# Splits and normalising passes taken off GpSimd and VectorE, and fp32 products from the state itself, in a fused four-layer graph kernel

**Trace summary.** How to read it: one execution, slowest core, us unless ns; L and a number is a source line. 1 busy time by engine, 2 the same in 40 slices (tenths; PEclk the granted TensorE clock), 3 DMA queues, 4 the chain that set the end, 5 groups by cost and what they waited for, 6 DMA issues and landing times.

```text
span 177.1 us, 2759 instructions; the slowest of 8 cores (175.3 to 177.1 us)
## 1 busy us (share of the span) xinstructions
PE 151.6 (86%) x889; PEld 123.2 (70%) x889; DVE 138.5 (78%) x426; ACT 108.2 (61%) x263; POOL 47.6 (27%) x62
## 2 busy tenths in 40 slices
PE   6959968785999999999999997889777956399992
PEld 2346735473988988899979996759656845385681
DVE  3764699999898757669898978896886779477794
ACT  2196793636074638669787874654817380879990
POOL 2478786974967201000000000000000000513000
PEclk9996999999699999999999999999999995589999
DMA  4799300000000000000000000000000000000035
GB/s 94 173 192 272 120 0 0 6 0 0 2 6 0 0 0 0 4 0 0 4 0 0 0 0 4 2 2 0 0 4 0 0 0 0 0 0 0 4 88 151
DMA packets 7226, 4.98 MB, mean 28 GB/s; under 512 B 811, under 2 KB 6316, under 8 KB 7212
## 3 DMA queue, kind: packets, MB, share of 16 engines
q1 hardware_dynamic: 7212, 4.81, 10.6%
HBM read 3.76 MB, written 1.05 MB: 27 GB/s over the span
## 4 chain that ended last, share of the span: by engine, by line
PE 49%; DVE 28%; ACT 13%; issue 3%; POOL 3%; DMA 2%; SPq 0%; DVEq 0%; POOLq 0%
PE bank L1043 8%; ACT z L884 7%; PE bank L1051 7%; PE bank L1045 7%; PE bank L1010 6%; PE bank L998 3%; PE bank L948 3%; DVE st L641 3%; DVE hL L741 3%; DVE xn L657 3%; PE bank L986 2%; DVE xin L799 2%; DMA xin<-in_x 2%; PE bank L1018 2%; DVE u L751 2%
## 5 line engine op out<-in xcount | busy, mean ns | idle before, releaser
L884 ACT ACTIVATE z<-bank,gb 128x256 f32<-128x256 f32 (+2 forms) x78 | 37.3, 527 | 26.8 <-PE bank L1051 26.4
L532 POOL TENSOR_TENSOR rs<-ve,half 128x4 f32<-128x4 f32 x16 | 17.6, 1104 | 26.6 <-DVE ve L652 26.6
L559 POOL MEMSET wh<- 128x4 f32 x4 | 0.4, 105 | 77.4 <-DVE e L728 77.4
L1043 PE MATMUL bank<-hH,WihH 128*128 128x256 f32 (+1 forms) x56 | 18.9, 349 | 1.8 <-ACT z L884 1.6
L1043 PE MATMUL bank<-hsH,WhhH 128*128 128x256 f32 (+1 forms) x56 | 15.9, 308 | 3.8 <-DVE hsH L733 3.8
L657 DVE TENSOR_SCALAR xn<-x,mv,rs 128x128 f32<-128x128 f32 x32 | 17.8, 616 | 1.6 <-POOL rs L532 1.6
L1045 PE MATMUL bank<-hH,WihL 128*128 128x256 f32 (+1 forms) x56 | 18.1, 333 | 0.0
L1051 PE MATMUL bank<-hL,WihH 128*128 128x256 f32 (+1 forms) x56 | 15.7, 339 | 2.0 <-DVE hL L741 1.9
L1045 PE MATMUL bank<-hsH,WhhL 128*128 128x256 f32 (+1 forms) x56 | 15.4, 299 | 0.0
L1043 PEld LDWEIGHTS bank<-hsH,WhhH 128*128 128x128 f32 x56 | 11.0, 197 | 4.7 <-issue 4.7
L868 ACT ACTIVATE z<-bank 128x384 f32<-128x384 f32 x16 | 7.7, 490 | 10.1 <-PE bank L998 10.0
(11 more groups left out here) (150 smaller groups left out, 401.8 us busy)
## 6 DMA issues: line engine op xcount, KB each, us to landing
xin<-in_x SPq DMA_DIRECT2D x8, 128.0 KB, 5.1
WihT<-in_wih_t SPq DMA_DIRECT2D x1, 1024.0 KB, 10.9
out<-xin SPq DMA_DIRECT2D x8, 128.0 KB, 1.9
WhhT<-in_whh_t SPq DMA_DIRECT2D x1, 768.0 KB, 9.4
mats<-in_sem_gcn_w SPq DMA_DIRECT2D x1, 320.0 KB, 8.3
graph_t<-in_graph SPq DMA_DIRECT2D x1, 256.0 KB, 4.8
rows_bc<-in_rows SPq DMA_DIRECT2D x1, 192.0 KB, 6.1
attW<-in_att_w SPq DMA_DIRECT2D x1, 64.0 KB, 7.4
```

The costliest lines, as they stand in the source:

```text
L532: g.tensor_tensor(rs[c][:, :], ve[c][:, 0, :], half[:, :], ALU.pow).then_inc(done, 1)
L884: return a(dst, src, ACT.Tanh, bias=gb[:, p - 1, which:which + 1], scale=(1.0 if which == G else 0.5) * (1.0 if p == 1 else 0.5))
L1043: mm_(dst, high[:, which * P:(which + 1) * P], xH, start=which in opens, stop=False, skip_group_check=True)
```

**Starting point.**

| What | Value |
|---|---|
| time, median of 3 runs | 180.52 us (180.16 to 180.58) |
| profiled execution | 178.81 us |
| span of its slowest core | 177.1 us (cores 175.3 to 177.1) |
| granted TensorE clock, mean of that core | 0.951 |
| TensorE busy | 151.6 us (86%), 889 matmuls |
| VectorE busy | 138.5 us (78%) |
| ScalarE busy | 108.2 us (61%) |
| GpSimd busy | 47.6 us (27%) |
| chain that ended last | PE 49%, DVE 28%, ACT 13%, POOL 3% |

**Computes.**

```python
def _lstm_last(Wih, Whh, bih, bhh, xs):          # xs [N, p, H]
    def step(carry, x_t):
        h, c = carry
        g = x_t @ Wih.T + h @ Whh.T + bias
        i, f, gg, o = jnp.split(g, 4, axis=-1)
        c = jax.nn.sigmoid(f) * c + jax.nn.sigmoid(i) * jnp.tanh(gg)
        h = jax.nn.sigmoid(o) * jnp.tanh(c)
        return ((h, c), None)
...
    h = jax.nn.relu(jnp.einsum('ts,bsh->bth', adj, x @ Wg0 + bg0))
    h = jax.nn.relu(jnp.einsum('ts,bsh->bth', adj, h @ Wg1 + bg1))
    for p in range(1, MAX_SKIP + 1):
        nw = Tv // p
        wins = h[:, :nw * p, :].reshape(Bv * nw, p, Hd)
        last = _lstm_last(Wih[p - 1], Whh[p - 1], bih[p - 1], bhh[p - 1], wins)
        idx = jnp.arange(nw) * p + (p - 1)
        h = h.at[:, idx, :].set(last.reshape(Bv, nw, Hd))
    return h
...
    h = jnp.maximum(_layernorm(x, axis=-1), 0.0)
    x = x + _L0_gnn_ref(h, adj, adj, ...)        # gated messages in, out and to itself
    h = jnp.maximum(_layernorm(x, axis=-1), 0.0)
    x = x + _L1_gnn_ref(h, L1_gnn_W, adj, L1_gnn_bias)
    h = jnp.maximum(_layernorm(x, axis=-1), 0.0)
    x = x + _L2_gnn_ref(h, adj, ...)             # the part above
    h = jnp.maximum(_layernorm(x, axis=-1), 0.0)
    x = x + _L3_gnn_ref(h, adj, L3_gnn_W, L3_gnn_a)   # graph attention
```

**Patch.**

- The states of LSTM layers two (its recurrence), three and four are no longer split. Their recurrences and the input products of layers three and four are one fp32 matmul for each gate, with the unsplit weight. The input products of layers three and four read the state where it lies, with a strided operand (every third or fourth element of a row). Only the inputs of layers one and two remain split (SPLIT). The steps H and L and the split weights of the rest fall away.
- The second and third norm are applied by ScalarE inside its ReLU, one pass for each graph; VectorE's xn falls away, and GpSimd makes the bias nb for all four norms.
- The self-loop term is added by VectorE (e, one pass for each graph) and no longer by GpSimd's e2 and s; the low half of h in layer two is made by VectorE.
- The tile tc has memory of its own, where it shared that of the input weights.
- The order of every engine's list is another one (all numbers of PLAN are replaced; they are left out here).

```diff
+SPLIT = (1, 2)
...
             if s:
-                pe += [at + "rH", at + "rig", at + "rfo"]
+                pe += [at + "rig", at + "rfo"]
...
-        if not (last and p == MAX_SKIP):
+        if last and p + 1 in SPLIT:
             dve += [at + "H", at + "L"]
...
-        "act": ["semH", "t0", "t1", "t2", "Wg0H", "W1H", "W2H", "U2H"],
-        "dve": ["warm", "half", "identb", "identr", "in0", "out0", "in1", "out1", "a_out", "a_in", "colsum", "ebH",
-                "maskb", "ebL", "W3H", "gb", "U4H", "gbO", "w2", "w2r", "w2b", "gbIF", "U3H", "w1", "W4H", "w1r"],
-        "pool": ["ones", "onesb", "zero", "ident", "sem0", "sem1", "dg", "semL", "r0", "r1", "Wg0L", "W2L", "U2L",
-                 "U4L", "W4L", "U3L", "W3L", "W1L"],
+        "pe": ["warm0", "colsum", "warm1"],
+        "act": ["t0", "t1", "semH", "t2", "Wg0H", "W2H", "W1H"],
+        "dve": ["half", "identr", "warm", "colsum", "ebH", "in0", "out0", "ebL", "out1", "maskb", "in1", "a_out",
+                "a_in", "gb", "gbIF", "w2", "w2r", "gbO", "w1", "identb", "w2b", "w1r"],
+        "pool": ["zero", "ident", "ones", "sem1", "dg", "r0", "r1", "onesb", "sem0", "semL", "Wg0L", "W2L", "W1L"],
...
-        "dve": ["st0", "ag0", "ve0", "xn0", "gz", "g", "u", "x1", "st1", "ag1", "ve1", "xn1",
-                "x2", "st2", "ag2", "ve2", "xn2"],
-        "pool": ["rs0", "nb0", "e2", "s", "rs1", "nb1", "h1L", "rs2", "nb2"],
+        "dve": ["st0", "ag0", "ve0", "gz", "g", "e", "u", "x1", "st1", "ag1", "ve1", "h1L", "x2", "st2", "ag2", "ve2"],
+        "pool": ["rs0", "nb0", "rs1", "nb1", "rs2", "nb2"],
...
-        "dve": ["x3", "st3", "ag3", "ve3", "xn3", "ee", "lr", "n0", "nm", "r01", "out01", "r23", "out23"],
+        "dve": ["x3", "st3", "ag3", "ve3", "ee", "lr", "n0", "nm", "r01", "out01", "r23", "out23"],
...
-ON_ACT = ("0", "3")
-for _tag in "0123":
-    _stage = "att" if _tag == "3" else "front"
-    _engine, _step = ("dve", "xn" + _tag) if _tag in ON_ACT else ("pool", "nb" + _tag)
-    STEPS[_stage][_engine].remove(_step)
...
-        WhhH, WhhL = sb("WhhH", [MAX_SKIP - 1, 4 * P], F32R), sb("WhhL", [MAX_SKIP - 1, 4 * P], F32R)
...
-        xn = per_chain("xn", [GB, P])
...
-        e0 = [WihT[:, c, :].rearrange("p (b d) -> p b d", b=GB) for c in range(CHAINS)]
...
-        tc, c2 = [WihT[:, c, :] for c in range(CHAINS)], flat_of(e2)
+        tc, c2 = per_chain("tc", [COLS]), flat_of(e2)
...
-                elif step[0] in "WU" and step[-1] == "L":
-                    k = int(step[1]) - (1 if step[0] == "W" else 2)
-                    full, high, low = {"W": (WihT, WihH, WihL), "U": (WhhT, WhhH, WhhL)}[step[0]]
-                    pool.wait_ge(*after_const("act" if step[:2] in ("W1", "W2", "U2") else "dve", step[:2] + "H"))
-                    g.tensor_tensor(low[:, k, :], full[:, k, :], high[:, k, :], ALU.subtract).then_inc(done, 1)
+                elif step[0] == "W" and step[-1] == "L":
+                    k = int(step[1]) - 1
+                    pool.wait_ge(*after_const("act" if k < 2 else "dve", step[:2] + "H"))
+                    g.tensor_tensor(WihL[:, k, :], WihT[:, k, :], WihH[:, k, :], ALU.subtract).then_inc(done, 1)
...
-                if step == "h1L":
-                    pool.wait_ge(*after("front", "act", c, step[:2] + "H"))
-                    g.tensor_tensor(hL[c][:, :, :], h[c][:, :, :], hH[c][:, :, :], ALU.subtract).then_inc(done, 1)
-
-                if step == "e2":
-                    pool.wait_ge(*after("front", "dve", c, "g"))
-                    g.tensor_tensor(e2[c][:, :, :], h[c][:, :, :], gg[c][:, :, 2:3].to_broadcast([P, GB, P]), ALU.mult
-                                    ).then_inc(done, 1)
-
-
-
-                if step == "s":
-                    pool.wait_ge(*after("front", "pool", c, "e2"))
-                    pool.wait_ge(*after("front", "act", c, "u1"))
-                    g.tensor_tensor(u1[c][:, :, :], u1[c][:, :, :], e2[c][:, :, :], ALU.add).then_inc(done, 1)
...
-                if step in ("W3H", "U3H", "W4H", "U4H"):
-                    p = int(step[1])
-                    name, full, high, k = (("wih", WihT, WihH, p - 1) if step[0] == "W" else ("whh", WhhT, WhhH, p - 2))
-                    dve.wait_ge(loaded[name], 16)
-                    v.tensor_copy(high[:, k, :], full[:, k, :]).then_inc(done, 1)
...
-                    if tag in ON_ACT:
-                        v.tensor_scalar(ve[c][:, 1, :], mv[c][:, :, 0], -1.0, None, ALU.mult)
+                    v.tensor_scalar(ve[c][:, 1, :], mv[c][:, :, 0], -1.0, None, ALU.mult)
                     v.tensor_scalar(ve[c][:, 0, :], mv[c][:, :, 1], EPS, None, ALU.add).then_inc(done, 1)
-
-            def normed(stage, dst, src, c, tag, done):
-                dve.wait_ge(*after(stage, "pool", c, "rs" + tag))
-                for b in range(GB):
-                    ins = v.tensor_scalar(dst[c][:, b, :], src[c][:, b, :], mv[c][:, b, 0:1], rs[c][:, b:b + 1],
-                                          ALU.subtract, ALU.mult)
...
+                if step == "h1L":
+                    dve.wait_ge(*after("front", "act", c, "h1H"))
+                    v.tensor_tensor(flat(hL[c]), flat(h[c]), flat(hH[c]), ALU.subtract).then_inc(done, 1)
...
+                if step == "e":
+                    dve.wait_ge(*after("front", "dve", c, "g"))
+                    dve.wait_ge(*after("front", "act", c, "u1"))
+                    for b in range(GB):
+                        ins = v.scalar_tensor_tensor(out=u1[c][:, b, :], in0=h[c][:, b, :], scalar=gg[c][:, b, 2:3],
+                                                     in1=u1[c][:, b, :], op0=ALU.mult, op1=ALU.add)
+                    ins.then_inc(done, 1)
                 if step == "u":
-                    dve.wait_ge(*after("front", "pool", c, "s"))
+                    dve.wait_ge(*after("front", "dve", c, "e"))
...
                 elif what == "H":
                     dve.wait_ge(*after(stage, "dve", c, at + "h"))
-                    if s < p - 1:
-                        v.tensor_copy(high[:, 0:n], h_[:, 0:n]).then_inc(done, 1)
-                    else:
-                        v.tensor_copy(phases_of(p + 1, c), by_phase(all_h, p + 1)).then_inc(done, 1)
+                    v.tensor_copy(phases_of(p + 1, c), by_phase(all_h, p + 1)).then_inc(done, 1)
                 elif what == "L":
                     dve.wait_ge(*after(stage, "dve", c, at + "H"))
-                    if s < p - 1:
-                        v.tensor_tensor(low[:, 0:n], h_[:, 0:n], high[:, 0:n], ALU.subtract).then_inc(done, 1)
-                    else:
-                        v.tensor_tensor(phases_of(p + 1, c, low=True), by_phase(all_h, p + 1), phases_of(p + 1, c),
-                                        ALU.subtract).then_inc(done, 1)
+                    v.tensor_tensor(phases_of(p + 1, c, low=True), by_phase(all_h, p + 1), phases_of(p + 1, c),
+                                    ALU.subtract).then_inc(done, 1)
                 elif what == "h":
                     dve.wait_ge(*after(stage, "act", c, at + "tc"))
...
             def normed_relu(dst, src, stage, c, tag, done, graphs=range(GB)):
-                if tag in ON_ACT:
-                    act.wait_ge(*after(stage, "pool", c, "nb" + tag))
-                    for b in graphs:
-                        ins = a(dst[c][:, b, :], src[c][:, b, :], ACT.Relu, bias=nb[c][:, b:b + 1],
-                                scale=rs[c][:, b:b + 1])
-                    ins.then_inc(done, 1)
-                else:
-                    act.wait_ge(*after(stage, "dve", c, "xn" + tag))
-                    a(dst[c][:, graphs[0]:graphs[-1] + 1, :], xn[c][:, graphs[0]:graphs[-1] + 1, :], ACT.Relu
-                      ).then_inc(done, 1)
+                act.wait_ge(*after(stage, "pool", c, "nb" + tag))
+                for b in graphs:
+                    ins = a(dst[c][:, b, :], src[c][:, b, :], ACT.Relu, bias=nb[c][:, b:b + 1], scale=rs[c][:, b:b + 1])
+                ins.then_inc(done, 1)
...
+            def full_products(places, weights, x_, opens, closes):
+
+                for which, dst in places:
+                    ins = mm_(dst, weights[:, which * P:(which + 1) * P], x_, start=which in opens, stop=closes,
                               skip_group_check=True)
                 return ins
...
-                places = [(which, half_bank[which]) for which in {"rH": (I, G, F, O), "rig": (I, G), "rfo": (F, O)}[what]]
-                if what == "rH":
-                    pe.wait_ge(*after_const("pool", "U2L"))
-                    pe.wait_ge(*after("lstm", "dve", c, "2.0H"))
-                    high_products(places, WhhH[:, p - 2, :], WhhL[:, p - 2, :], hsH[c], ()).then_inc(done, 1)
-                else:
-                    pe.wait_ge(*after("lstm", "dve", c, "2.0L"))
-                    low_products(places, WhhH[:, p - 2, :], hsL[c], True).then_inc(done, 1)
+                pe.wait_ge(loaded["whh"], 16)
+                pe.wait_ge(*after("lstm", "dve", c, "2.0h"))
```

(167 more changed lines are left out.)

**Estimate beforehand.** VectorE was taken to bound the kernel from 20 to 40 us, with TensorE busy throughout from 60 to 80 us. Front -5 us and LSTMs +1 us: 180.5 - 5 + 1 = 176.5 us, between 171.5 and 183.0.

**Effect.** New time over old: 1.0625, so slower.

The changed kernel takes 191.74 us (median) against 180.42 us: the ratio is 1.0625, with a 95% interval of 1.0586 to 1.0664. The profiled execution took 191.41 us, its slowest core 189.7 us.

What follows compares the result with a forecast made beforehand.

Steps and rivals of the forecast that it cites:

- the price of one product: LSTM recurrences and layer three and four inputs: three products of 0.24 us become one of 0.86 us for 512 columns, about 8 us more.
- The rival: Input products of layers three and four: strided operand reads at half speed, added 25 us half on chain, near 189 us; one in five.
- 5 us gained in the front: Front: normalising passes move from VectorE to ScalarE, VectorE ends some 9 us lighter, graphs delivered about 5 us earlier.
- the 1 us for the LSTMs: LSTM layers: twice 3.1 us and about 1 us of shorter splits saved, against 8 us more on TensorE: +1 us.
- The reason given for the front: Front: VectorE, the bound between 20 and 40 us, is relieved of normalising passes, so graphs come about 5 us earlier.

**Why the prediction was wrong.**

The cause of the measured outcome is the strided operand of the fp32 input products in LSTM layers three and four. With as many columns of the same tile read side by side instead (those of other nodes), the kernel took 170.31 us instead of 191.74 us, and the durations of the records say the same: TensorE spent 21.3 us less on these products. With the operand kept right but sorted first by one fp32 copy on VectorE, it took 173.44 us, where the kernel before took 180.4 us.

**The step that failed** is the price of one product. The prediction allowed the LSTM part 1 us more; from the fourth sum of layer two to the last residual behind the LSTMs it took 117.6 instead of 95.6 us, 22.0 us more. The prediction took 0.86 us for 512 columns from a contiguous fp32 product of the attention and used it for the strided ones too, about 8 us more for all products together. Measured from start to start, a strided product of 512 columns (a step of four elements) takes 2 x 0.895 = 1.79 us, 2.1 times as long as a contiguous one at 2 x 0.428 = 0.86 us; one of 336 columns (a step of three) takes 1.6 times as long. In that stretch TensorE was busy without a break (42 us of fp32 products, these and the recurrences, stand on end in the chain of waits), so the whole 21.3 us came through to the end.

**The rival was named and set too low.** The prediction held half speed of the strided operand possible, gave it one chance in five, and priced it at 12.5 us by putting half of the added time on the chain. The rate was about right for a step of four (2.1 times as long) and too high for a step of three (1.6 times); the share on the chain was not a half but all of it. The chance should have been higher: no row of the kernel before priced such an operand, and in that kernel TensorE read every LSTM input from a sorted, contiguous tile, so nothing in its trace spoke for the contiguous price either.

The Trainium skill, SBUF — State Buffer, under Specifications (TRN2), states 16-byte cachelines that need at least two hits a line for full bandwidth. The runs agree. With one fp32 element in 16 bytes (a step of four) a column takes 0.895 us / 512 = 1.75 ns, with two (a step of two) 0.88 ns, side by side 0.84 ns. A step of three, where only some of the lines hold two, takes 1.34 ns. An estimate from the 1.75 ns fits these: if that is the price of each line reached, a step of three, with three lines for four elements, comes to 1.31 ns, and a step of two, with one line for two, to 0.88 ns.

**The other steps, with the stride taken out.** The run with side-by-side columns is set here against the kernel before, by the medians over eight cores. The fourth chain's sum of layer two starts at 53.2 instead of 59.3 us, 6.0 us earlier; from there to the last residual behind the LSTMs it takes 95.1 instead of 95.3 us; the rest takes 18.9 instead of 21.7 us. (On the slowest cores the three are 7.3 us gained, 1.3 us lost and 2.7 us gained.) The prediction had said 5 us gained in the front, 1 us lost in the LSTMs, and nothing behind them. The gain behind them was not foreseen: 108 TensorE records are left there before and 83 after, so it goes with the new order. And the 1 us for the LSTMs leaves out a cost even without the stride: it took the splits off the chain whole, though they also sorted the state. With the state sorted by a copy, and so read rightly and contiguously, this stretch takes 99.1 us, 3.7 us more than before. That this kernel still took only 173.44 us, 3 us less than the 176.5 us forecast, is luck as far as the forecast goes: the gains ahead of the LSTMs and behind them were larger than forecast, and so was the loss between.

**The reason given for the front does not hold by itself.** The prediction said that VectorE, relieved of its normalising passes, would deliver about 5 us earlier. With the front part of the change alone, in the old order and with the LSTM part untouched, the kernel took 180.21 us, ratio 1.0029 (0.9988 to 1.0069). VectorE was indeed busy for some 8 us less in the first 60 us, but the fourth sum of layer two came only 0.8 us earlier (58.5 instead of 59.3 us, medians over eight cores). The 6 us in the full change therefore need something else as well: the new order of the lists, the weight splits that fell away in the front, or the granted clock, which over the first 60 us was 0.91 to 0.97 on the cores of the kernel before, 0.89 to 0.97 with the front part alone, and 1.00 on all cores of the changed kernel. Which of them was not tried and stays open.

**What to carry to other kernels.**

Before a matmul reads its operand strided to save a sorting copy, price the stride: a step of two fp32 elements cost 5%, three 60%, four 110%, and with one sorting copy for each tile (0.61 or 1.09 us) the kernel won back 18.3 of the 21.4 us. A copy that a split makes may do a second job, sorting, and falls away with it unnoticed. Relief of the busiest engine of a stage need not bring the stage forward: some 8 us less work for VectorE brought 0.8 us here, and on the core looked at TensorE waited for ScalarE instead. Before a difference between two kernels is read off their slowest cores, look at the others: the slowest core of the run with the front part alone reached the fourth sum of layer two 3.6 us behind the median of its eight cores.

**What the hardware showed that was not expected.**

TensorE's fp32 rate depends on the step of the moving operand in a sharp way: 0.84 ns a column side by side, 0.88 at a step of two, 1.34 at three and 1.75 at four, at a granted clock of 1.00, while the weights were the same. On VectorE a sorting copy took 1.07 ns an element at a step of four (1024 elements, 1.09 us) and 1.21 ns at a step of three (504 elements, 0.609 us), where the contiguous cast of 512 weights in the kernel before took 0.82 ns (0.419 us). That is 30% more at a step of four, where TensorE took 110% more, and 48% at a step of three, where TensorE took 60%; the lengths differ, so the two steps are not compared with each other on VectorE.
